# Unread matrix products in TensorE's gaps, split tile bookkeeping and more result buffers in a two-layer gated cross-attention kernel

## What was changed

A helper issues products of 128 x 128 by 128 x 512 in bf16 into a PSUM bank whose content nobody reads afterwards. They are put between the rounding of h, the down products and the query projections of layer 0, after the first staging of queries, and in the last pipeline step and before the first two expert tiles. `begin_tiles` is cut into `count_tiles` and `name_tiles`, called at different slots or tiles; batch 6's four row scatters are cut into two before and two after the last normalisation; the second weight pack is loaded behind the rows of tiles 0 and 1; the result buffers go from three to five and the index sets from four to seven.

```diff
+YB, NAMES = 5, 7
...
-        to_row = [sb(f"to_row{i}", [P, 2], U32, d) for i in range(4)]
+        to_row = [sb(f"to_row{i}", [P, 2], U32, d) for i in range(NAMES)]
...
-        yout = [sb(f"yout{i}", [P, SLOT], scope=d) for i in range(3)]
+        yout = [sb(f"yout{i}", [P, SLOT], scope=d) for i in range(YB)]
...
-            for n in range(2):
-                load_weights(n)
+            load_weights(0)
             for i in range(2):
                 sp.wait_ge(sem(f"rows_sorted{i}"), 64 * 3)
             for n in range(2):
                 load_rows(n)
+            load_weights(1)
             for n in range(2, WB):
                 load_weights(n)
                 load_rows(n)
...
-            def sort_rows(b):
+            def sort_rows(b, tiles=(0, 1)):
...
                 if n == BATCH:
-                    sort_rows(n - 2)
+                    sort_rows(n - 2, (0,))
                 fourth_norm(Step(0, n - 1, BATCH))
...
+                if n == BATCH:
+                    sort_rows(n - 2, (1,))
...
                     if is_step(s, BATCH - 1) and k == 14:
-                        begin_tiles(0)
+                        count_tiles(0)
+                        name_tiles(0)
+                    if is_step(s, BATCH) and k == 6:
+                        count_tiles(1)
                     if is_step(s, BATCH) and k == 12:
                         take_tokens(0)
+                        name_tiles(1)
                         take_tokens(1)
-                        begin_tiles(1)
...
                     find_place(BATCH - 1, bank[4][:, 16:40])
-                    begin_tiles(2)
+                if n == 2:
+                    count_tiles(2)
+                if n == 3:
+                    name_tiles(2)
...
+            def keep_busy(n, out):
+                for _ in range(n):
+                    mm(out[:, :], wgu_t[:, 0, :], wgu_t[:, 0:4, :].rearrange("p c n -> p (c n)"))
...
+            pe.wait_ge(sem("h_done"), CH * NBLK - 1)
+            keep_busy(9, bank[6])
+            for n in range(CH):
+                pe.wait_ge(sem("h_scaled"), n + 1)
+                keep_busy(2, bank[6])
             pe.wait_ge(sem("h_done"), CH * NBLK)
...
                 ins.then_inc(sem("xn3_turned"), 1)
+                keep_busy(3 if k < NBLK - 1 else 2, bank[6])
                 pe.wait_ge(sem("xn3_t_ready"), k + 1)
...
             for k in range(NBLK):
+                if k:
+                    pe.wait_ge(sem("h_scaled"), CH * k + 2)
+                    keep_busy(2, bank[6])
+                    pe.wait_ge(sem("h_scaled"), CH * k + 3)
+                    keep_busy(3, bank[6])
+                if k == NBLK - 1:
+                    pe.wait_ge(sem("var_done"), LN3 + 1)
+                    keep_busy(6, bank[6])
                 down_product(k)
             for k in range(NBLK):
+                if 0 < k < NBLK - 1:
+                    keep_busy(4, bank[6])
+                    pe.wait_ge(sem("rstd_done"), LN3 + k + 1)
+                    keep_busy(2, bank[6])
                 project_q(k)
+            keep_busy(3, bank[6])
...
                         slot_q(m, 0)
+                        keep_busy(3, bank[6])
...
                         rank_choices(BATCH - 2, bank[1])
+                        keep_busy(2, bank[5])
...
                         turn_tokens(0)
+                        keep_busy(2, bank[5])
                         hidden(0)
                         turn_tokens(1)
+                        keep_busy(2, bank[5])
                         hidden(1)
...
                         ins.then_inc(sem("sums_turned"), 1)
+                        if is_step(s, BATCH):
+                            pe.wait_ge(sem("q_shifted"), 2 * BATCH)
+                            keep_busy(5, bank[5])
...
                         ins.then_inc(sem("inv_spread"), 1)
+                        if is_step(s, BATCH):
+                            keep_busy(3, bank[5])
...
                         ins.then_inc(sem("wo_done"), 1)
+                        if is_step(s, BATCH):
+                            keep_busy(7, bank[5])
```

More of the change, by code:

```diff
@@ L459, in load_sums @@
                 sp.dma_start(y_in[k][:, :, :, :], y_tiles[:, BT * k:BT * k + BT, :, :]).then_inc(sem(f"y_landed{k}"), 16)
-            for i in range(3):
-                sp.wait_ge(sem(f"y_out{i}"), 32 * ((NT - 1 - i) // 3 + 1))
+            for i in range(YB):
+                sp.wait_ge(sem(f"y_out{i}"), 32 * ((NT - 1 - i) // YB + 1))
             load_sums(0)
@@ L613, in sort_rows @@
                 pool.wait_ge(sem("xn4_ready"), b + 1)
-                for i in range(2):
+                for i in tiles:
                     for k in range(2):
@@ L670, in scatter @@
                     pool.indirect_dma_start(
-                        out=y_rows[:, :], out_offset=bass.IndirectOffsetOnAxis(ap=to_row[n % 4][:, i:i + 1], axis=0),
-                        in_=yout[n % 3][:, i * P:(i + 1) * P], in_offset=None)\
-                        .then_inc(sem(f"y_out{n % 3}"), 16)
+                        out=y_rows[:, :], out_offset=bass.IndirectOffsetOnAxis(ap=to_row[n % NAMES][:, i:i + 1], axis=0),
+                        in_=yout[n % YB][:, i * P:(i + 1) * P], in_offset=None)\
+                        .then_inc(sem(f"y_out{n % YB}"), 16)
             for n in range(NT):
@@ L854, in load_sums @@
                 act.dma_start(y_in[k][:, :, :, :], y_tiles[:, BT * k:BT * k + BT, :, :]).then_inc(sem(f"y_landed{k}"), 16)
-            for i in range(3):
-                act.wait_ge(sem(f"y_out{i}"), 32 * ((NT - 1 - i) // 3 + 1))
+            for i in range(YB):
+                act.wait_ge(sem(f"y_out{i}"), 32 * ((NT - 1 - i) // YB + 1))
             load_sums(1)
@@ L1323, in shares, with count_tiles @@
                 dve.tensor_tensor(weight[:, :, 1], weight[:, :, 0], soft[:, 1, :], ALU.mult).then_inc(sem("v_step"), 1)
-            def begin_tiles(phase):
-                first, tiles = PHASES[phase]
-                cols = slice(first, first + tiles)
+            def count_tiles(phase):
+                tiles = PHASES[phase][1]
                 n = 15 * phase
                 exact = (SLOT - 1) / 2.0
-                full, wide = [P, EXPERTS, EXPERTS], [P, tiles, EXPERTS]
-                iota = tile_iota[:, 0:tiles]
+                full = [P, EXPERTS, EXPERTS]
                 dve.wait_ge(sem("counted"), phase + 1)
@@ L1351, in begin_tiles, with name_tiles @@
                    .then_inc(sem("v_step"), 1)
+            def name_tiles(phase):
+                first, tiles = PHASES[phase]
+                cols = slice(first, first + tiles)
+                n = 15 * phase
+                wide = [P, tiles, EXPERTS]
+                iota = tile_iota[:, 0:tiles]
                 dve.wait_ge(sem("v_step"), n + 7)
@@ L1385, in take_tokens @@
                    .then_inc(sem("named"), 1)
-                if n >= 4:
-                    dve.wait_ge(sem(f"y_out{(n - 4) % 3}"), 32 * ((n - 4) // 3 + 1))
+                if n >= NAMES:
+                    dve.wait_ge(sem(f"y_out{(n - NAMES) % YB}"), 32 * ((n - NAMES) // YB + 1))
                 dve.wait_ge(sem("named"), 2 * n + 1)
-                dve.scalar_tensor_tensor(to_row[n % 4][:, :], names, -1.0, spare[n % 2][:, :], ALU.add, ALU.add)\
+                dve.scalar_tensor_tensor(to_row[n % NAMES][:, :], names, -1.0, spare[n % 2][:, :], ALU.add, ALU.add)\
                    .then_inc(sem("named"), 1)
@@ L1395, in weigh @@
                 dve.wait_ge(sem(f"w_landed{n % WB}"), 16 * (n // WB + 1))
-                if n >= 3:
-                    dve.wait_ge(sem(f"y_out{n % 3}"), 32 * (n // 3))
-                dve.tensor_tensor(yout[n % 3][:, :].rearrange("p (i d) -> p i d", d=DM),
+                if n >= YB:
+                    dve.wait_ge(sem(f"y_out{n % YB}"), 32 * (n // YB))
+                dve.tensor_tensor(yout[n % YB][:, :].rearrange("p (i d) -> p i d", d=DM),
                                   bank[5][:, 0:SLOT].rearrange("p (i d) -> p i d", d=DM),
```

## The computation

```python
x = x + jnp.tanh(g_xattn[0]) * _L0_xattn_ref(_layernorm(x, axis=-1), ctx_1024, ctx_1024, L0_xattn_WK, L0_xattn_WQ, L0_xattn_WV)
x = x + jnp.tanh(g_ffn[0]) * _L0_ffn_ref(_layernorm(x, axis=-1), L0_ffn_clip_x, L0_ffn_clip_down, L0_ffn_w_gate, L0_ffn_w_up, L0_ffn_w_down)
x = x + jnp.tanh(g_xattn[1]) * _L1_xattn_ref(_layernorm(x, axis=-1), ctx_1024, ctx_1024, L1_xattn_Wq, L1_xattn_bq, L1_xattn_Wk, L1_xattn_bk, L1_xattn_Wv, L1_xattn_bv, L1_xattn_We, L1_xattn_be)
x = x + jnp.tanh(g_ffn[1]) * _L1_ffn_ref(_layernorm(x, axis=-1), L1_ffn_gate_w, L1_ffn_gate_b, L1_ffn_w1, L1_ffn_b1, L1_ffn_w2, L1_ffn_b2)
...
# the layer 0 feed-forward: h is scaled by its maximum over everything before it is rounded
h = _act_fake_quant(jax.nn.silu(gate) * up, clip_down[0])
return jnp.einsum('bsi,hi->bsh', h, _weight_fake_quant(w_down))
...
# the layer 1 feed-forward
scores, idx = jax.lax.top_k(gates, K)          # K = 2 of E = 8
h = jax.nn.gelu(xf @ w1e + b1e, approximate=False)
y = h @ w2e + b2e
acc + we[:, None] * y
```

## Where the time went without the edit

| what | value |
|---|---|
| median of 3 runs | 395.38 us (393.43 to 395.67) |
| the profiled execution | 393.81 us |
| its span | 392.1 us, 7394 instructions |
| TensorE busy | 307.4 us (78%) |
| VectorE busy | 261.1 us (67%) |
| ScalarE busy | 202.0 us (52%) |
| GpSimd busy | 161.4 us (41%) |
| mean granted TensorE clock | 0.888 of full speed |

### Profiler output for the unedited kernel

The page is one execution under the profiler, slowest core; times in us unless marked ns, Lnnn a source line. Parts: engine busy times, 40 slices in busy tenths (PEclk is TensorE's granted clock), DMA queues, the critical chain, the costliest instruction groups (busy, mean ns, idle before and its releaser), DMA issues.

```text
span 392.1 us, 7394 instructions
## 1 busy us (share of the span) xinstructions
PE 307.4 (78%) x2316; PEld 248.3 (63%) x2317; DVE 261.1 (67%) x870; ACT 202.0 (52%) x411; POOL 161.4 (41%) x293
## 2 busy tenths in 40 slices
PE   1898972633577899999999999986698999999800
PEld 0787751103235678777877787763587999999800
DVE  4788885998865988787979797947275232223216
ACT  1465742739434667655665656565244453443504
POOL 4613351802627001407173634535627654544510
PEclk9999995655556999999999999999599999999965
DMA  7766725551100111102010101003745788777155
GB/s 200 273 244 235 273 37 72 85 114 18 30 10 2 40 23 27 36 17 54 22 49 22 50 22 48 9 22 101 215 140 180 227 244 256 220 231 240 36 169 172
DMA packets 30618, 43.76 MB, mean 112 GB/s; under 512 B 5075, under 2 KB 24086, under 8 KB 30198
## 3 DMA queue, kind: packets, MB, share of 16 engines
q1 hardware_dynamic: 25798, 35.71, 31.9%
q0 software_dynamic: 3008, 6.23, 5.1%
q10 hardware_dynamic: 1776, 1.38, 1.1%
HBM read 21.99 MB, written 15.01 MB: 94 GB/s over the span
## 4 chain that ended last, share of the span: by engine, by line
PE 41%; POOL 17%; issue 17%; DVE 13%; DMA 7%; ACT 3%; DVEq 1%; POOLq 0%; SPq 0%; ACTq 0%
PE bank L1449 37%; POOL y_rows L670 11%; DMA k_all<-k_hi 4%; DVE nmax L1191 2%; POOL k_all L315 2%; DMA y_in<-y_rows 2%; DVE xn L926 2%; POOL sorted_rows L617 2%; PE bank L1697 1%; PE bank L1709 1%; POOL x L558 1%; DMA x<-in_x 1%; POOL rstd L500 1%; DVE h L1105 1%; PE bank L1491 1%
## 5 line engine op out<-in xcount | busy, mean ns | idle before, releaser
L833 ACT ACTIVATE probs<-bank 128x512 f32<-128x512 f32 x128 | 71.0, 596 | 43.9 <-PE bank L1449 43.4
L1191 DVE TENSOR_REDUCE nmax<-bank 128x2 f32<-128x512 f32 x128 | 81.9, 680 | 5.3 <-PE bank L1449 4.6
L844 ACT ACTIVATE hid<-bank,wbuf 128x256 f32<-128x256 f32 x92 | 39.6, 474 | 50.8 <-PE bank L1449 50.8
L670 POOL DMA_INDIRECT y_rows<-yout,to_row x46 | 44.2, 960 | 40.2 <-DVE yout L1398 32.3
L1449 PE MATMUL bank<-q_st,k_quad 128*128 128x256 f32 x256 | 55.4, 306 | 0.8 <-ACT probs L833 0.7
L1449 PE MATMUL bank<-k_quad,q_st 128*128 128x256 f32 x256 | 53.7, 297 | 2.2 <-DVE nmax L1191 1.1
L1449 PE MATMUL bank<-xg_t,wbuf 128*128 128x256 f32 x184 | 45.7, 393 | 2.4 <-issue 1.8
L1449 PEld LDWEIGHTS bank<-q_st,k_quad 128*128 128x128 f32 x256 | 38.1, 190 | 11.9 <-ACT probs L833 11.2
L1449 PE MATMUL bank<-wbuf,hid 128*128 128x128 f32 x368 | 45.0, 275 | 0.5 <-DVE yout L1398 0.5
L1449 PEld LDWEIGHTS bank<-k_quad,q_st 128*128 128x128 f32 x256 | 40.7, 198 | 4.5 <-DVE nmax L1191 2.0
L1449 PEld LDWEIGHTS bank<-wbuf,hid 128*128 128x128 f32 x368 | 43.0, 192 | 0.8 <-DVE yout L1398 0.7
(11 more groups left out here) (237 smaller groups left out, 588.7 us busy)
## 6 DMA issues: line engine op xcount, KB each, us to landing
wbuf<-in_moe_pack SPq DMA_DIRECT2D x23, 578.0 KB, 4.1
sorted_rows<-zeros SPq DMA_DIRECT2D x15, 572.0 KB, 4.2
k_quad<-k_all SPq DMA_DIRECT2D x64, 48.0 KB
xg<-sorted_rows SPq DMA_DIRECT2D x23, 132.0 KB, 3.5
ctx_in<-in_ctx SPq DMA_DIRECT2D x8, 128.0 KB, 2.7
x<-in_x SPq DMA_DIRECT2D x4, 256.0 KB, 4.7
k_all<-k_hi SPq DMA_DIRECT2D x16, 64.0 KB
k_all<-k_lo SPq DMA_DIRECT2D x16, 64.0 KB
```

The lines of the kernel that those rows point to most:

```text
L670: pool.indirect_dma_start(out=y_rows[:, :], out_offset=bass.IndirectOffsetOnAxis(ap=to_row[n % 4][:, i:i + 1], axis=0), in_=yout[n % 3][:, ...
L833: act.activation(probs[quad % 2][:, j, :, :], bank[2 + j % 2][:, :] .rearrange("p (r s) -> p r s", r=2), ACT.Exp, scale=SC1)\
L844: act.activation(hid[n % 2][:, ch, :], bank[ch][:, 0:SLOT], ACT.Gelu, bias=wbuf[n % WB][:, B1P + ch:B1P + ch + 1]).then_inc(sem("gelued"), 1)
L1191: dve.tensor_reduce(nmax[m.par][:, gp, qt, :, j], bank[QUERY_BANKS[u % 3]][:, :].rearrange("p (r s) -> p r s", r=2), AX.X, ALU.max, negate ...
```

## Forecast, written ahead of the run

VectorE and GpSimd were taken to bound layer 0's tail until about 112 us, then a chain alternating TensorE and ScalarE, and TensorE the running expert tiles. 395.4 - 3 - 3.5 gave about 389 us, range 385 to 393.

## Measured

The edit saved 1.5% of the run time.

The changed kernel takes 389.66 us (median of 4 runs, 389.07 to 390.20) against 394.62 us for the kernel before in the same comparison (4 runs, 393.43 to 395.67). The ratio is 0.9853 with a 95% interval of 0.9817 to 0.9889, so it is 1.1% to 1.8% faster. The profiled executions differ by a little less: the span falls from 392.1 to 388.4 us.

What follows compares the result with a forecast made beforehand.

Steps and rivals of the forecast that it cites:

- Layer 0: Layer 0's tail from about 112 us: fillers hold the clock up in projection, transposes, staging and first scores; gain 3 us.
- the experts: Head of the expert tiles: TensorE reaches its steady, fully busy run sooner; gain 3.5 us.
- The first expert product at full clock: Tile 0's product, 3.75 us against 1.97 us for the same product of tile 1: full clock saves 1.8 us.
- Rows behind one pack: Tile 0, whose transposes waited 2.06 us for rows, starts about 1.7 us earlier with one weight pack ahead of them.
- The gap before tile 4: Expert tiles at 298 us: splitting the last bookkeeping removes most of the 1.20 us gap.
- late naming: Naming tiles 7 to 22 two tiles later may cost about 1 us while tile 7's rows land.
- Result buffers and index sets: Running expert tiles, TensorE busy for all of 20 us: five result buffers and seven index sets gain nothing.

## Review

### Why the prediction was right

The time was forecast as 389 us and came out at 389.66 us. The main cause of the gain is TensorE's granted clock, which the unread products (fillers) raised (mean of the span 0.888 before, 0.934 after). Put alone into the kernel before they gave 389.34 us and a ratio of 0.9850, the whole of the change's 0.9853; the changed kernel without them took 396.00 us, ratio 1.0012 to the kernel before.

The total was helped by luck. The forecast was a gain of 6.4 us, and 5.0 us were measured; the kernel before took 394.62 us in this comparison, 0.8 us less than the 395.4 us that the forecast started from. Of the two stages, layer 0 gave about what was forecast, and the experts 1.6 us in the profiled pair in place of 3.5 us: two of the forecast's terms for them were wrong.

**Layer 0, forecast 3 us: right.** The forecast said that until 112 us VectorE and GpSimd set the pace, and that from there the chain goes through TensorE at half clock. The first reduction over scores moved from 122.81 to 120.34 us, 2.47 us, and the fillers of this stretch alone gave 392.05 us against 395.22 us. Fillers ahead of the query projections alone raised the clock to full from 92 to 104 us and made nothing faster (397.45 us against 395.54 us); those among the projections alone gave 392.19 us. So the clock is worth something only where TensorE is on the chain. The lead lasted: the last batch of the attention is 2.30 us earlier (268.00 against 270.30 us).

The profiled pair shows less of this than is usual. In the profiled execution of the kernel before, the clock rose by itself to 1.00 from 118 to 120 us, and the last query projection took 1.12 us. The three other profiled versions without fillers in this stretch had their first reduction at 123.76 to 124.19 us and the last batch at 271.68 to 271.82 us, so against them the gain is 3.4 to 3.8 us. This is also why the profiled pair differs by less than the medians.

The Trainium skill's page "TensorE: Matmul & The Clock Gate", section "HAM oscillation — how this bites in real kernels", tells of a loop whose products each come after a wait and run at half rate; its remedy is to restructure the loop or to pad a dimension of the product. The traces agree on the rate: the same query projection took 2.08 us with a granted clock of 0.50 around it and 1.12 us at 1.00. Here the waits were filled with unread products instead.

The parts of the expert stage can be told apart by counting from the end of the attention, the transposes of its last batch, to the products of an expert tile's rows with its first weights and to the last scatter of result rows in the chain that ended last (us, one profiled execution each):

| version | tile 2's first product | tile 4's first product | last scatter |
|---|---|---|---|
| before | 19.04 | 28.11 | 101.10 |
| before, with all fillers | 16.31 | 25.37 | 98.40 |
| changed | 17.75 | 25.46 | 99.48 |
| changed, both packs ahead of the rows | 16.69 | 24.40 | 98.41 |
| changed, tiles 7 to 22 named one tile earlier | 17.52 | 25.23 | 98.16 |
| changed, both of these | 16.45 | 24.16 | 97.28 |

**The first expert product at full clock, forecast 1.8 us: right, and too small.** It took 1.97 us in place of 3.75 us. The fillers brought 2.7 us by tile 2, since the work just ahead of tile 0 runs at the full clock too (the last batch's output projection took 1.16 us in place of 2.08 us). The fillers of the last pipeline step and the first tiles alone gave 393.52 us, ratio 0.9935 (0.65%, about 2.6 us by the ratio, 1.7 us by the medians).

**Rows behind one pack, forecast 1.7 us: wrong.** The step that failed was the reading of tile 0's 2.06 us wait for rows. I put it down to two packs of 578 KB ahead of the rows. SyncE's request for the rows moved from 276.09 to 273.69 us, but 2.30 us of these 2.40 us is the lead of layer 0. What sets it is the wait until the scattered rows have landed, and while SyncE waits the DMA engines are 2% busy (272 to 274 us). With both packs ahead again the request came 5.99 us after the last batch's transposes in place of 5.69 us, tile 1's product no longer waited 0.84 us for its pack, and tile 2's product and the last scatter came 1.1 us sooner after the attention. So by the traces the reordering cost 1.1 us; the time, 388.72 us, points the same way but is within the noise. Why the scattered rows take that long to land was not tried.

By the Trainium skill's page "DMA: Bandwidth & Descriptors", section "Issuing engines are not separate DMA queues", transfers of all engines run on the same 16 DMA engines and interleave. From that one would expect a second pack to delay the scattered rows. The runs show no more than 0.3 us of it.

**The gap before tile 4, forecast 1.2 us less about 1 us for late naming: right in both signs and in size.** From tile 2's product to tile 4's it was 9.07 us before and 7.71 us after, 1.36 us less. But from there to the last scatter it was 1.03 us more, because the rows of tile 7 were asked for at 300.54 us, after the naming: tile 7's product started 4.55 us after tile 6's instead of 3.73 us, and the two tiles behind it lost another 0.3 us. Counted and named one tile earlier, the rows were asked for at 298.77 us, tile 7's product followed tile 6's after 3.73 us, and that stretch was as short as before (72.93 against 72.99 us).

**Result buffers and index sets, forecast nothing: right for the steady tiles, wrong for tiles 4 to 7.** TensorE is busy for all 20 us from 320 to 340 us before and after. But with three buffers and four index sets in the changed kernel VectorE waited 3.51 us for a scatter just ahead of the naming of tiles 7 to 22, and the kernel took 392.14 us. I looked for the buffers' effect where TensorE is the bound, not where VectorE's order puts the bookkeeping behind the wait for an index set. With the bookkeeping whole at tile 1, three buffers were enough for 389.34 us; but in four other profiled versions of that kind VectorE's wait was longer and TensorE lost 0.99 to 1.27 us by it.

Batch 6's row scatters, cut into two and two by the change, were not put back alone, so their share stays open; it is part of the 396.00 us without fillers.

With both packs first, the naming one tile earlier, tiles 5 and 6 named after tile 1's copy, and one filler behind each pair of the first batch's score products, the kernel took 387.01 us, ratio 0.9787.

### What to carry to other kernels

Where a chain alternates between TensorE and slower engines at half clock, unread products in the waits can buy the full clock, but only the part of the stretch where TensorE is on the chain pays; put the fillers there and just ahead of it. When a block of bookkeeping is moved later to close a gap, look for who reads its result, and when: here most of the 1.36 us won at tile 4 was lost again three tiles later, in a wait for rows and a pack. Test the parts of a change of several parts alone and together; here one part did everything, and undoing a second and moving a third back by one tile took the kernel from 389.66 us (389.07 to 390.20) to 387.61 us (387.10 to 388.82).

### What the runs showed that was not expected

The clock can fall again right behind the stretch that the fillers covered. Windows of the changed kernel (us, TensorE's busy us, its granted clock, DMA share, GB/s):

```profile
122.00:124.00 2.00, 1.70 (x8) 1.00 0.00 0
124.00:126.00 2.00, 1.70 (x7) 0.90 0.00 0
126.00:128.00 2.00, 2.00 (x10) 0.50 0.14 31
```

VectorE's reductions set the pace from 120 us on (8 in 4.88 us, 0.61 us each); at full clock TensorE has gaps between its pairs of products, and at 126 us it is at half clock. The same code does not always lose it: of the nine profiled versions that have the fillers among the query projections and none among these score products, the clock fell in four and stayed at 1.00 in five. Where it stayed low for 6 us, in the changed kernel and in the kernel before with all fillers, the stretch from the first reduction to the last batch took 147.66 and 147.72 us; in the other seven it took 147.15 to 147.21 us. So a dip of that length seems to cost about 0.5 us. With one extra filler behind each pair of the first batch's score products there was no dip in the one trace taken, which is too little to say that the filler did it.

Luck with the clock also seems to be much of the kernel's spread. The profiled run of the kernel before had a granted clock of 1.00 from 118 to 120 us, and its last query projection took 1.12 us; in the changed kernel without fillers this was 2.07 us at 0.50, and the first reduction came 1.38 us later. Over 25 runs the kernel before ranged from 393.35 to 397.58 us: the 16 runs up to 395.56 us had mean granted clocks of 0.883 to 0.896, the nine slower ones 0.875 to 0.884. With all fillers and nothing else, 4 runs ranged from 388.90 to 390.58 us, and the fastest version, with the extra filler, 6 runs from 386.76 to 387.43 us. That the clock causes the spread was argued, not tested; the varying wait for a scatter to release an index set is a rival, though the changed kernel without fillers, whose trace has no such wait, ranged as widely (394.49 to 397.78 us).
